# A four-layer graph network: the order of loads, constants and weight rounding at the head of the program

**Profiler page.** The page is one execution under the profiler, slowest core; times in us unless marked ns, Lnnn a source line. Parts: engine busy times, 40 slices in busy tenths (PEclk is TensorE's granted clock), DMA queues, the critical chain, the costliest instruction groups (busy, mean ns, idle before and its releaser), DMA issues.

```text
span 1138.2 us, 21726 instructions
## 1 busy us (share of the span) xinstructions
PE 1018.7 (90%) x7136; PEld 938.7 (82%) x7136; DVE 940.9 (83%) x3112; ACT 786.6 (69%) x1991; POOL 666.4 (59%) x1022
## 2 busy tenths in 40 slices
PE   1788999999999999999999999999999999999962
PEld 1677988889888888988888889888888988888852
DVE  4357988888898888888988888898888889888763
ACT  2455776877777777777777877777777777777653
POOL 6326656665666666666556665666666666656441
PEclk9988999999999999999999999999999999999986
DMA  6000110111111011111110111111011111100000
GB/s 189 29 20 1 29 34 6 39 37 39 38 38 38 7 32 38 39 38 38 39 32 8 37 39 39 38 38 38 5 34 38 38 39 38 38 19 11 10 10 18
DMA packets 69135, 37.97 MB, mean 33 GB/s; under 512 B 2336, under 2 KB 68384, under 8 KB 69024
## 3 DMA queue, kind: packets, MB, share of 16 engines
q1 hardware_dynamic: 69024, 36.59, 11.1%
HBM read 28.19 MB, written 8.39 MB: 32 GB/s over the span
## 4 chain that ended last, share of the span: by engine, by line
DVE 45%; PE 33%; POOL 12%; issue 4%; ACT 3%; DMA 1%; DVEq 0%; SPq 0%; POOLq 0%
PE banks L1075 8%; PE banks L1077 8%; PE banks L1076 8%; DVE ST L789 7%; POOL CH L498 3%; POOL CH L494 3%; POOL RS L421 3%; DVE X L826 3%; PE banks L1288 3%; PE banks L1289 2%; DVE HLR L935 2%; DVE MV L795 2%; DVE Q L909 2%; DVE banks L911 2%; ACT banks L633 2%
## 5 line engine op out<-in xcount | busy, mean ns | idle before, releaser
L1075 PE MATMUL banks<-SH,WHI 128*128 128x256 f32 x576 | 174.0, 302 | 17.4 <-DVE SL L839 17.4
L1077 PE MATMUL banks<-SH,WLO 128*128 128x256 f32 x576 | 166.4, 289 | 0.0
L1076 PE MATMUL banks<-SL,WHI 128*128 128x256 f32 x576 | 166.1, 288 | 0.0
L1075 PEld LDWEIGHTS banks<-SH,WHI 128*128 128x128 f32 x576 | 110.9, 193 | 24.4 <-issue 24.4
L419 POOL TENSOR_TENSOR VE<-MV,EPS 128x4 f32<-128x4 f32 x96 | 19.1, 199 | 174.4 <-DVE NM L797 174.4
L546 ACT ACTIVATE XH<-X,NR,RS 128x128 f32<-128x128 f32 x256 | 104.9, 482 | 14.8 <-POOL NR L423 14.7
L1076 PEld LDWEIGHTS banks<-SL,WHI 128*128 128x128 f32 x576 | 111.4, 193 | 0.0
L1077 PEld LDWEIGHTS banks<-SH,WLO 128*128 128x128 f32 x576 | 110.9, 193 | 0.0
L421 POOL TENSOR_TENSOR RS<-VE,MHALF 128x4 f32<-128x4 f32 x96 | 97.4, 1014 | 7.5
L1081 PE MATMUL banks<-EYE,XH 128*128 128x128 f32 x384 | 60.9, 282 | 44.7 <-ACT XH L546 25.5
L1081 PEld LDWEIGHTS banks<-EYE,XH 128*128 128x128 f32 x384 | 45.1, 142 | 59.8 <-DVE NML L884 28.1
(11 more groups left out here) (189 smaller groups left out, 3853.8 us busy)
## 6 DMA issues: line engine op xcount, KB each, us to landing
X<-in_x SPq DMA_DIRECT2D x32, 256.0 KB, 4.2
ADJ<-in_adj SPq DMA_DIRECT2D x32, 256.0 KB, 4.4
ADJT<-in_adjT SPq DMA_DIRECT2D x32, 256.0 KB, 3.1
out<-OUT SPq DMA_DIRECT2D x32, 256.0 KB, 3.4
ROWV<-in_rows SPq DMA_DIRECT2D x1, 513.5 KB, 5.7
X<-in_split_w SPq DMA_DIRECT2D x1, 512.0 KB, 6.2
WSTAGE<-in_split_w SPq DMA_DIRECT2D x1, 512.0 KB, 5.9
X3M<-in_split_w SPq DMA_DIRECT2D x1, 512.0 KB, 6.7
```

The lines of the kernel that those rows point to most:

```text
L1075: mm(o, wh, hi, start=start, stop=False)
L1076: mm(o, wh, lo, start=False, stop=False)
L1077: return mm(o, wl, hi, start=False, stop=stop)
```

**Starting point.**

| | before |
|---|---|
| median of 3 runs (lowest, highest) | 1140.63 us (1139.18, 1141.36) |
| the profiled execution: time, span | 1140.01 us, 1138.2 us |
| granted clock of TensorE, mean | 0.978 |
| TensorE matmul busy | 1018.7 us (90%) |
| VectorE busy | 940.9 us (83%) |
| ScalarE busy | 786.6 us (69%) |
| GpSimd busy | 666.4 us (59%) |
| VectorE busy, tenths, in slices 1 to 4 of 28.5 us | 4, 3, 5, 7 |
| TensorE busy, tenths, in slices 1 to 4 | 1, 7, 8, 8 |

**Reference program.**

```python
def _layernorm(x, axis=-1, eps=1e-05):
    m = jnp.mean(x, axis=axis, keepdims=True)
    v = jnp.var(x, axis=axis, keepdims=True)
    return (x - m) / jnp.sqrt(v + eps)

# L0 (adj is adj + I here)
    deg = adj.sum(axis=-1)
    deg_inv_sqrt = deg ** (-0.5)
    deg_inv_sqrt = jnp.where(jnp.isinf(deg_inv_sqrt), 0.0, deg_inv_sqrt)
    adj_norm = deg_inv_sqrt[:, :, None] * adj * deg_inv_sqrt[:, None, :]
    h = jnp.einsum('bnf,fo->bno', x, W)
    out = jnp.einsum('bnm,bmo->bno', adj_norm, h)
    return out + b

# L1, beginning
    h = _bn(_conv1d(xc, conv1_w, 0), bn1_g, bn1_b, bn1_m, bn1_v)
    h = jax.nn.relu(h)
    h = _bn(_conv1d(h, conv2_w, 8), bn2_g, bn2_b, bn2_m, bn2_v)
...
    msg = jax.nn.relu(x @ w_msg.T + b_msg)
...
h = jnp.maximum(_layernorm(x, axis=-1), 0.0)
x = x + _L0_gnn_ref(h, adj, ...)
h = jnp.maximum(_layernorm(x, axis=-1), 0.0)
x = x + _L1_gnn_ref(h, adj, ...)
h = jnp.maximum(_layernorm(x, axis=-1), 0.0)
x = x + _L2_gnn_ref(h, adj, ...)
h = jnp.maximum(_layernorm(x, axis=-1), 0.0)
x = x + _L3_gnn_ref(h, adj, ...)
```

**Change tried.** The loads of the identity masks (EYE) and of the bias rows (ROWV) go behind the first group's nodes and adjacencies. Of the rows only the first layer's bias comes then; the rest is loaded behind the second group. Each of these loads has its own semaphore. `constants` runs at the start of GpSimd's program, in place of at the first `rs1`, and the operation on one row moves from it to the first `lnw`. ScalarE rounds all four stages of weights behind the first `u0e`, where two were ahead of `hp` and two behind it. VectorE's low parts and tap sums stand behind the first `bn1`, where they were ahead of the first `x1`.

```diff
--- before.py
+++ after.py
@@ -210,7 +210,10 @@
         adj_in = [sem(f"adj_in{s}") for s in range(4)]
         adjT_in = [sem(f"adjT_in{s}") for s in range(4)]
         out_stored = [sem(f"out_stored{s}") for s in range(4)]
-        consts_in = sem("consts_in")
+        cols_in = sem("cols_in")
+        eye_in = sem("eye_in")
+        bias0_in = sem("bias0_in")
+        rows_in = sem("rows_in")
         weights_in = sem("weights_in")
         stage_in = [sem(f"stage_in{k}") for k in range(STAGES)]
         split_hi = sem("split_hi")
@@ -303,9 +306,7 @@
 
         @block.sync
         def _(sp):
-            sp.dma_start(EYE[:], eye).then_inc(consts_in, 16)
-            sp.dma_start(COLV[:], cols).then_inc(consts_in, 16)
-            sp.dma_start(ROWV[:], rows.partition_broadcast(128)).then_inc(consts_in, 16)
+            sp.dma_start(COLV[:], cols).then_inc(cols_in, 16)
 
             def load(g):
                 if g.has(2):
@@ -324,9 +325,14 @@
                 sp.dma_start(out_d[g.n], OUT[:, g.slot % 2]).then_inc(out_stored[g.slot], 16)
 
             def weights():
+                sp.dma_start(EYE[:], eye).then_inc(eye_in, 16)
+                sp.dma_start(ROWV[:, 0:D], rows[0:D].partition_broadcast(128)).then_inc(bias0_in, 16)
                 sp.dma_start(W0[:], w0).then_inc(weights_in, 16)
                 sp.dma_start(WMSG[:], wmsgT).then_inc(weights_in, 16)
                 sp.dma_start(THETA[:], theta).then_inc(weights_in, 16)
+
+            def later_weights():
+                sp.dma_start(ROWV[:, D:], rows[D:].partition_broadcast(128)).then_inc(rows_in, 16)
 
             def split_weights():
                 for k in range(STAGES):
@@ -340,6 +346,7 @@
                     weights()
                     split_weights()
                     load(group(0, 1, 0))
+                    later_weights()
                 elif g is not None and (not isinstance(turn, int) or turn * ROUND + step + 1 < GROUPS):
                     load(g)
                 if d is not None:
@@ -370,7 +377,6 @@
             small(pp.memset(MHALF[:], -0.5))
             small(pp.memset(EPS[:, 0:4], LN_EPS))
             small(pp.memset(EPS[:, 4:8], L2_LN_EPS))
-            pool.wait_ge(consts_in, 48)
 
             def constants():
                 small(pp.memset(HLR[:], 1.0))
@@ -379,7 +385,7 @@
                 small(pp.memset(ring(3, 20, 8).bitcast(F32), 1.0))
                 small(pp.memset(C1[:], 0.0))
                 small(pp.memset(CD[:], 0.0))
-                small(pp.tensor_scalar(row_of("L2_gnn_ln_b"), row_of("L2_gnn_ln_b"), -1.0, None, ALU.add))
+                pool.wait_ge(cols_in, 16)
                 for k in (0, 1):
                     bn = f"bn{k + 1}_"
                     small(pp.tensor_scalar(CT[:, 0:1], col(bn + "v"), BN_EPS, None, ALU.add))
@@ -392,6 +398,8 @@
                     small(pp.tensor_scalar(CG[:, k:k + 1], CT[:, 3:4], 0.5, None, ALU.mult))
                 small(pp.tensor_scalar(CG[:, 2:3], col("bhh_n"), 0.5, None, ALU.mult))
                 pp.tensor_copy(CG[:, 3:4], col("bih_n")).then_inc(consts_ready, 1)
+
+            constants()
 
             def pw0(g):
 
@@ -423,8 +431,6 @@
                 return pp.tensor_tensor(NR[k][:, p], NM[k][:, p], RS[k][:, p], ALU.mult)
 
             def rs1(g):
-                if g.first:
-                    constants()
                 rstd(1, g).then_inc(p_rs[1], 1)
 
             def rs2(g):
@@ -456,6 +462,8 @@
 
             def adji(g):
 
+                if g.first:
+                    pool.wait_ge(eye_in, 16)
                 pool.wait_ge(adjT_in[g.slot], (g.turn + 1) * 16)
                 pp.tensor_tensor(ADJI[:], ADJT[:, g.slot], mask(0), ALU.add).then_inc(p_adji, 1)
 
@@ -468,6 +476,8 @@
                                  ALU.subtract).then_inc(p_cd, 1)
 
             def xb(g):
+                if g.first:
+                    pool.wait_ge(bias0_in, 16)
                 pool.wait_ge(x_in[g.slot], (g.turn + 1) * 16)
                 pp.tensor_tensor(XB[:], X[:, g.slot % 2], row("L0_gnn_b"), ALU.add).then_inc(p_xb, 1)
 
@@ -490,6 +500,9 @@
                                  ALU.mult).then_inc(p_hsd, 1)
 
             def lnw(g):
+                if g.first:
+                    pool.wait_ge(rows_in, 16)
+                    small(pp.tensor_scalar(row_of("L2_gnn_ln_b"), row_of("L2_gnn_ln_b"), -1.0, None, ALU.add))
                 pool.wait_ge(a_ch, g.n + 1)
                 pp.tensor_tensor(CH[:], CH[:], row("L2_gnn_ln_w"), ALU.mult).then_inc(p_lnw, 1)
 
@@ -554,16 +567,14 @@
             def hp(g):
 
                 p = g.slot % 2
-                if g.first:
-                    high_parts(0, 2)
                 act.wait_ge(p_rs[0], g.n + 1)
                 affine(HP, X[:, p], SC0[:, p], BI0[:, p], ACT.Relu).then_inc(a_hp, 1)
-                if g.first:
-                    high_parts(2, STAGES)
 
             def u0e(g):
                 act.wait_ge(pe_u0, g.n + 1)
                 aa(UT[:], bank("u0"), ACT.Copy).then_inc(a_u0, 1)
+                if g.first:
+                    high_parts(0, STAGES)
 
             def xh1(g):
                 p = g.slot % 2
@@ -816,9 +827,6 @@
 
             def x1(g):
                 s = g.slot
-                if g.first:
-                    low_parts()
-                    tap_sums()
                 dve.wait_ge(pe_y0, g.n + 1)
                 dve.wait_ge(p_rs[0], g.n + 1)
                 dve.wait_ge(p_xb, g.n + 1)
@@ -830,6 +838,9 @@
             def bn1(g):
                 dve.wait_ge(v_x1, g.n + 1)
                 stats(1, g, X1[:, g.slot]).then_inc(v_bn[1], 1)
+                if g.first:
+                    low_parts()
+                    tap_sums()
 
             def c1L(g):
                 if g.first:
@@ -855,6 +866,8 @@
                 vv.tensor_tensor(AT[:], bank("dist"), ADJT[:, g.slot], ALU.mult).then_inc(v_at, 1)
 
             def msgp(g):
+                if g.first:
+                    dve.wait_ge(rows_in, 16)
                 dve.wait_ge(pe_msg, g.n + 1)
                 vv.tensor_tensor(MSG[:], pair_wide("msg", D + 3)[:, :, 0:D], row("L1_gnn_b_msg"),
                                  ALU.add).then_inc(v_msgp, 1)
@@ -1329,7 +1343,7 @@
                     last = mm(wide[:, j], H3L[:, j], wh, start=False, stop=True)
                 last.then_inc(pe_hg, 1)
 
-            pe.wait_ge(consts_in, 48)
+            pe.wait_ge(eye_in, 16)
             pe.wait_ge(weights_in, 48)
 
             def one_step(turn, step):

```

**Predicted.** The prediction took the first low half of the transposed nodes, at 32.89 us, to set the span's end. Its terms came to 0.4 us saved at best, some tenths lost at worst; it expected 1140.3 us, range 1138.5 to 1142.1 us.

**Effect.** New time over old: 1.002, so close to no change.

| | before | changed |
|---|---|---|
| median, 20 executions each | 1139.98 us | 1142.87 us |
| ratio to before (95% interval) | | 1.002 (1.0013 to 1.0027) |
| lowest | 1139.02 us | 1138.20 us |
| profiled execution: time, span | 1140.01 us, 1138.2 us | 1138.20 us, 1136.4 us |
| TensorE, VectorE, GpSimd busy | 1018.7, 940.9, 666.4 us | 1017.0, 940.6, 669.0 us |

The change costs about 2.9 us in the medians, or 0.2%. One execution of the changed kernel took 1680.52 us at a granted clock of 0.567; it stands in the median and in no ratio. It shows what the change was to do, not what it mostly does. Eighteen others lie between 1141.21 and 1143.56 us; the trace of such an execution is in the first experiment.

The account below looks back on a forecast made before the run.

Parts of the forecast that it names:

- The end follows from the first low half: Head: the span's end follows from steady work's start, the first low half of the transposed nodes, at 32.89 us before.
- The constants keep GpSimd until about 10.4 us: GpSimd, head: constants end near 10.4 us, earlier nodes meet it busy, first scales come near 15.2 against 15.9 us.
- the two terms named: First scales on GpSimd: bias add starts 2 us later; KEEP and SC without roundings beside them save 1.7 us.
- The two small operations of the first scales (KEEP and SC) go to 0.2 us: GpSimd, first scales: 0.2 us each with the roundings gone, from 0.86 and 1.21 us.
- VectorE reaches the low half near 32.5 us: VectorE, after second statistics: four roundings, two tap sums, next statistics, then low half reached 32.5 us; 0.4 us saved at best.
- Three operations may each wait up to 1.2 us: GpSimd, second scales: its three operations fall among VectorE's roundings and may each wait up to 1.2 us.
- some tenths lost: Path to the first low half: the worst case of the sum, some tenths of a us lost.
- The slower end: Second scales: three GpSimd operations each held a whole rounding, node tile 0.9 us later, longer slow-clock start: 1143.2 us; slower chance 0.10.

Follow-up runs that it names:

- the first experiment: The changed kernel run again unaltered, to trace an execution of usual length: 1142.42 us median of 11, ratio 1.0018 to the kernel before.

**Why the prediction was wrong.**

The main cause: with the weight rounding behind the second statistics, VectorE runs four roundings and two tap sums, all with two inputs, without a break, just as GpSimd begins the second layer norm's scales. In the traced execution of usual length GpSimd's first addition of 128x4 elements is held through all six and takes 5.72 us in place of 0.20 us. The scales come 2.7 us later than before, the first low half of the transposed nodes 2.66 us later, and the kernel 2.9 us later in the median (1142.87 against 1139.98 us). With the rounding alone moved the kernel took 1143.27 us; with the rounding alone put back it took 1137.98 us; with nothing changed but a wait that keeps VectorE from starting the roundings until the scales are done it took 1140.21 us. The kernel before took 1139.72 us beside the first of these and 1139.8 us beside the other two.

The six changed traces, as offsets in us to the kernel before, with TensorE's granted clock from 66 to 84 and from 100 to 120 us (0.81 and 0.83 before):

| traced execution | first low half | low half of the fourth group | time | clock |
|---|---|---|---|---|
| whole change, its fastest execution (1138.20 us) | -0.46 | -1.40 | -1.81 | 0.91, 0.91 |
| whole change, usual length (1142.57 us) | +2.66 | +2.96 | +2.56 | 0.81, 0.91 |
| whole change with the wait | +1.28 | +2.12 | +2.23 | 0.81, 0.83 |
| rounding put back | -1.86 | -1.61 | -2.34 | 0.91, 0.84 |
| rounding alone moved | +3.74 | +3.91 | +3.13 | 0.81, 0.91 |
| whole change, filler products on TensorE in both kernels (against before with fillers) | +2.28 | +2.76 | +2.28 | 1.00, 1.00 |

Point by point:

- *The end follows from the first low half.* Held in sign in all six traces, in size only roughly: up to 1.4 us came or went behind the first low half, about 0.9 us of it within the next three groups. In the fastest execution a higher clock goes with the gain. With the wait the clock in both stretches is that of before, and 0.8 us were still lost by the fourth group; why is open.
- *The constants keep GpSimd until about 10.4 us, so the earlier nodes bring nothing at once, and the first scales gain 0.7 us.* The constants ended at 10.37 us and the first scales were 0.9 us earlier. But the two terms named, a bias add 2 us later and 1.7 us saved on two held operations, add up to a loss of 0.3 us. The gain needs a term that the sum left out: before, GpSimd also waited 0.43 and 0.81 us for VectorE's first statistics and degrees, which are now done at 6.79 us, ahead of it.
- *The two small operations of the first scales (KEEP and SC) go to 0.2 us.* Held: 0.20 us each.
- *VectorE reaches the low half near 32.5 us; 0.4 us saved at best.* Where GpSimd's operation slipped in behind the first rounding it was 32.43 us, 0.46 us saved, in the fastest of the twenty executions. That match is luck in part: a bias add of GpSimd made one tap sum take 1.76 us in place of 0.68 us. Without that, in the execution of usual length, VectorE was through its list at 31.42 us, 1.1 us ahead of the forecast, and waited for the transposed nodes.
- *Three operations may each wait up to 1.2 us, so some tenths are lost at worst.* This step failed. The wait was sized by one operation of VectorE, from two holds of 0.86 and 1.21 us in the kernel before. There the first two roundings stood by themselves (13.08 to 15.59 us) and met the first scales; over the longer run, from 18.58 to 22.24 us, GpSimd had only constants to make. Behind the second statistics there are six in a row, 5.8 us of work, and a single operation waited 5.5 us for all of them. The two others then ran free. The term "some tenths lost" measures 2.7 us.
- *The slower end: three holds of a rounding each, the node tile transposed 0.9 us later, a longer slow-clock start, 1143.2 us.* Its place was right, its mechanism only in part. There was one long hold, and the clock was not needed: with TensorE kept busy at full clock in both kernels the profiled executions still differed by 2.28 us. That its time is close to the measured one is therefore luck. It was the usual case, and was given a tenth. Holds of about one rounding did occur, in the fastest execution, where the first two operations took 1.12 and 1.88 us in place of 0.20 and 1.03 us.

SBUF is the on-chip memory that the tiles lie in. The Trainium skill, in "SBUF — State Buffer", section "Who interferes with whom", states that a VectorE instruction with two inputs in SBUF contends with a GpSimd instruction that reads SBUF, not with one that only writes it. It adds that a VectorE instruction with at most one SBUF input, outside the two-port modes, does not contend. The traces agree: the held operations all read SBUF, and the held addition is let go at 30.16 us, where the run of six ends (30.10 us) and the statistics, with one input, have begun. In the kernel before, GpSimd's clear of 640 elements, which only writes, took 0.63 us while VectorE ran a rounding, and 0.64 us in the changed kernel with no rounding beside it. For VectorE's two-port modes the same section has whoever issues first keep the shared ports for the whole instruction, and the other fully blocked. One such block would account for 1.12 us in the one execution, and for the 2.26 us of a rounding of VectorE that met a bias add. It does not account for 5.72 and 5.89 us, which span six instructions; there the measurement decides.

Not settled: how the six operations pass the hold from one to the next, and what lets GpSimd in earlier in some cases. In the fastest execution it got in after the first rounding. In the kernel before, an operation of GpSimd that started at 20.99 us, in the run of two-input operations from 18.58 us on, took 0.97 us in place of 0.58 us and so was held for about 0.4 us. The changed kernel was traced twice without other edits, once each way, and once with fillers, with the long hold; that its other short times (1139.4 and 1139.7 us among eleven) are of the rare kind is a guess. The loads and the constants were not tried apart. Their joint gain of 1.8 us shows in the trace as GpSimd being free at 25.44 us for the second scales instead of 27.28 us; the nodes, landed at 4.4 us, waited for GpSimd until 10.3 us.

**What to carry to other kernels.**

When work of VectorE is moved to where GpSimd has a short operation on the critical chain, size the possible hold by the whole unbroken run of two-input operations, not by one of them. An ordering wait costs less (here 1.70 us of added idle time went with a median 2.2 us shorter), and so does a place where the short operation falls under one-input operations (0.20 us, with the rounding put back); a mere break in the run was not tried. Where parts of a change can be parted, do so: here the new places of the loads and the constants together were worth 1.8 us and the rounding's late place cost 4.4 us. Look at more than one profile when the times scatter, since the one at hand may be the rare case.

**What the runs showed of the hardware.**

- An addition of 128x4 elements on GpSimd took 0.20 us in the same place with VectorE idle, and 1.12 or 5.72 us beside the same six operations of VectorE, in different executions; a 128x1 addition took 5.89 us instead of 0.19 us.
- It goes both ways: a rounding of VectorE took 2.26 us instead of 1.22 us, and a tap sum 1.76 us instead of 0.68 us, where a bias add of GpSimd was running or got in first.
- Operations of GpSimd that only write were not held: clears of 640 and 576 elements took 0.63 and 0.58 us under VectorE's roundings, and 0.64 and 0.58 us without them.
- In the kernel before, TensorE idles 4.0 us before its first product of the third step (at 69.02 us) and 3.0 us in the fourth (at 102.25 us), and is then granted 1.2 GHz for a while: 0.50 and 0.51 of full clock from 69 to 75 us, 0.50 from 104 to 108 us, and 1.00 again from 75 and from 110 us, after products without a gap. Filler products in these and the earlier gaps kept it at 2.4 GHz and made the kernel before 7.4 us faster (1132.36 against 1139.72 us). "TensorE: Matmul & The Clock Gate" of the Trainium skill, section "What's actually happening", has the low rate as the default that activity lifts. These rows agree; the start of the span does not show it, as the profile has 1.00 for the first 10 us, in which TensorE does nothing.
